# Eight-core transformer stack: the scan stage from logarithms with x handed over features first, and the local attention of two layers as one pipeline with its products

## The edit

In the scan stage x comes from the host with features on rows (`xT`), is loaded as bf16 straight into `xb`, and once more in f32 into `xr` near the end of the stage. `W_aiv` is laid out by tile on the host. Sigmoids, root and quotients become exponents: with e = exp(-z), log a is -log(1 + e), and running sums of logarithms replace running products, by one scan over 2048 elements that a mask restarts at each chunk. Buffers come in two sets, taken from `xr`, and VectorE does tile j-1's states between tile j's clamp and exponent. In the local layers one block of 16 steps holds products, norms, rotation and attention: step s makes q and k of a pair of heads for 512 tokens and one tile of v, while the scores of step s-2 and the values of step s-3 run. Scores have keys on the partitions, so the exponential's output is the operand of the values' product as it stands; its bias is one bound from the norms' scales, and masks are multiplied into it in bf16. Sums of the rows come from a product with ones. Working buffers lie in `xr[4:8]`, which is spilled to memory before the first product and read back in the output projection.

```diff
+                q.wait_ge(h_done, 7)
+                for k in range(4):
+                    q.dma_start(out=xr[k][:], in_=dram["xT"][128 * k:128 * (k + 1), :]).then_inc(c.x_lo, 16)
+                q.wait_ge(h_done, 8)
+                for k in range(4, 8):
+                    q.dma_start(out=xr[k][:], in_=dram["xT"][128 * k:128 * (k + 1), :]).then_inc(c.x_hi, 16)
...
+                load_w(0)
+                for nb in range(NB):
+                    q.dma_start(out=c.XB[:].rearrange("p (d t) -> p d t", d=8)[:, :, blk(nb)],
+                                in_=bass.AP(dram["xT"].tensor, 512 * nb, [[T, 128], [128 * T, 8], [1, 512]])).then_inc(x_in[nb], 16)
...
+                    q.wait_ge(wav_in[j % 2], 16 * (j // 2 + 1))
+                    for kind, h in z_order(j):
+                        n = 2 * j + h
+                        if kind == "v":
...
+                def exp_a(j, h):
+                    q.wait_ge(za_mm, 2 * j + h + 1)
+                    if j >= 2 and h == 0:
+                        q.wait_ge(h_done, j - 1)
...
+                def logs(j):
+                    b = bufs(j)
+                    q.wait_ge(clamped, j + 1)
+                    q.activation(out=b[2][:], in_=b[0][:], func=AF.Ln, bias=1.0).then_inc(sp_done)
+                    q.activation(out=b[1][:], in_=b[0][:], func=AF.Square, bias=1.0).then_inc(sq_done)
+                def log_t(j):
+                    b = bufs(j)
+                    q.wait_ge(sq_done, j + 1)
+                    q.activation(out=b[1][:], in_=b[1][:], func=AF.Ln, bias=c.cmisc[:, 3:4]).then_inc(lnt_done)
+                def log_i(j):
+                    b = bufs(j)
+                    q.wait_ge(e_i, 2 * j + 2)
+                    q.activation(out=b[3][:], in_=b[3][:], func=AF.Ln, bias=1.0).then_inc(spi_done)
...
+                def expand(j):
+                    b = bufs(j)
+                    q.wait_ge(g_part, j + 1)
+                    q.activation(out=b[3][:], in_=b[0][:], func=AF.Exp, scale=-1.0).then_inc(d_done)
+                    q.wait_ge(g_done, j + 1)
+                    q.activation(out=b[1][:], in_=b[1][:], func=AF.Exp).then_inc(eg_done)
+                for j in range(NDT):
+                    if j == 0:
+                        q.wait_ge(nbias, 1)
+                        exp_a(0, 0)
+                        exp_i(0, 0)
+                        exp_a(0, 1)
+                        exp_i(0, 1)
+                        logs(0)
+                        log_t(0)
+                        log_i(0)
+                    else:
+                        exp_a(j, 0)
+                        exp_a(j, 1)
+                        logs(j)
+                        log_t(j)
+                        exp_i(j, 0)
+                        exp_i(j, 1)
+                        log_i(j)
+                    chunks(j)
+                    expand(j)
...
+                def clamp(j):
+                    b = bufs(j)
+                    q.wait_ge(e_a, 2 * j + 2)
+                    q.tensor_scalar(out=b[0][:], in0=b[0][:], scalar1=5e-9, scalar2=1e10, op0=OP.max, op1=OP.min).then_inc(clamped)
+                def exponent(j):
+                    b = bufs(j)
+                    q.wait_ge(sp_done, j + 1)
+                    q.wait_ge(sq_done, j + 1)
+                    q.tensor_tensor_scan(out=b[0][:], data0=keep[:], data1=b[2][:], initial=0.0, op0=OP.mult, op1=OP.add)
+                    q.drain()
...
+                    q.tensor_scalar(out=k[:, 32:64], in0=k[:, 0:32], scalar1=LOGMAX, scalar2=None, op0=OP.min)
+                    q.drain()
+                    q.tensor_scalar(out=k[:, 0:32], in0=k[:, 0:32], scalar1=-1.0, scalar2=None, op0=OP.mult).then_inc(lc_done)
+                    q.wait_ge(lnt_done, j + 1)
+                    q.scalar_tensor_tensor(out=b[1][:], in0=b[1][:], scalar=0.5, in1=b[2][:], op0=OP.mult, op1=OP.subtract)
+                    q.wait_ge(spi_done, j + 1)
+                    q.drain()
+                    q.scalar_tensor_tensor(out=b[2][:], in0=b[0][:], scalar=LOGMAX, in1=b[3][:], op0=OP.min, op1=OP.subtract).then_inc(g_part)
+                    q.drain()
+                    q.tensor_tensor(out=b[1][:], in0=b[1][:], in1=b[2][:], op=OP.add).then_inc(g_done)
+                def states(j):
+                    b = bufs(j)
+                    for h in range(2):
+                        q.wait_ge(v_mm, 2 * j + h + 1)
+                        if h == 0:
+                            q.wait_ge(eg_done, j + 1)
+                        q.tensor_tensor(out=half(b[1], h), in0=vs[h], in1=half(b[1], h), op=OP.mult).then_inc(w_done)
+                    q.drain()
+                    q.tensor_tensor_scan(out=b[2][:], data0=keep[:], data1=b[1][:], initial=0.0, op0=OP.mult, op1=OP.add)
+                    q.drain()
+                    q.wait_ge(d_done, j + 1)
+                    q.tensor_tensor(out=FW[:], in0=last(b[3]), in1=last(b[2]), op=OP.mult)
+                    q.drain()
+                    q.wait_ge(c_done, j + 1)
+                    q.tensor_tensor(out=FW[:], in0=FW[:], in1=CC[j % 2][:, 32:64], op=OP.mult)
+                    q.drain()
+                    q.tensor_tensor_scan(out=FW[:], data0=FW[:], data1=FW[:], initial=0.0, op0=OP.add, op1=OP.bypass)
+                    q.drain()
+                    q.tensor_tensor(out=INC[:, 1:32], in0=CC[j % 2][:, 0:31], in1=FW[:, 0:31], op=OP.mult)
+                    q.drain()
+                    q.tensor_tensor(out=b[2][:].rearrange("p (c j) -> p c j", c=32), in0=b[2][:].rearrange("p (c j) -> p c j", c=32),
+                                    in1=bass.AP(INC, 0, [[32, 128], [1, 32], [0, 64]]), op=OP.add)
+                    q.drain()
+                    q.tensor_tensor(out=hb[j][:], in0=b[2][:], in1=b[3][:], op=OP.mult).then_inc(h_done)
+                q.memset(keep[:], 1.0)
+                q.drain()
+                q.memset(bass.AP(keep, 0, [[T, 128], [64, 32]]), 0.0)
+                q.memset(INC[:, 0:1], 0.0)
+                q.wait_ge(ld_done, 16 * n_const)
+                q.tensor_scalar(out=ndb[:], in0=c.dbc[:], scalar1=-1.0, scalar2=None, op0=OP.mult).then_inc(nbias)
...
+                for j in range(NDT + 1):
+                    if j < NDT:
+                        clamp(j)
                     if j:
...
             for do in range(NDT):
                 ps = pm if do % 2 == 0 else pb
                 q.wait_ge(mm_done, do + 1)
+                if x_late and do % 4 == 0:
+                    q.wait_ge(x_late[do // 4], 64)
...
+    def units(a):
+        nb = a // 4
+        if nb == 0:
+            return [(0, [(0, 0, 512)]), (128, [(1, 128, 512)]), (256, [(2, 256, 512)]), (384, [(3, 384, 512)])]
+        k0 = 4 * nb
+        return [(0, [(k0, 0, 512)]), (0, [(k0 - 1, 0, 512)]),
+                (0, [(k0 - 4, 0, 128), (k0 + 1, 128, 512)]),
+                (0, [(k0 - 2, 0, 384), (k0 + 3, 384, 512)]),
+                (0, [(k0 - 3, 0, 256), (k0 + 2, 256, 512)])]
...
+                    q.dma_start(out=dst[:], in_=dram[name]).then_inc(small_in, 16)
+                if L == 0:
+                    for j in range(NDT):
+                        q.dma_start(out=bass.AP(dram["sc_xspill"].tensor, j * 128 * T, [[T, 128], [1, T]]),
+                                    in_=xr[j][:, 0:T]).then_inc(c.x_spill, 16)
+                else:
+                    for j in range(4):
+                        q.dma_start(out=bass.AP(dram["sc_x1"].tensor, j * 128 * T, [[T, 128], [1, T]]),
+                                    in_=xr[4 + j][:, 0:T]).then_inc(spilled, 16)
                 for j in range(NDT):
                     q.dma_start(out=gbc[:, j:j + 1], in_=col(dram["l1f_lng"], L * D + 128 * j)).then_inc(c.lay_in, 16)
...
+                def product(n):
+                    s, side = n // 2, n % 2
+                    nb, d4 = s // 4, s % 4
+                    if nb == 0:
+                        q.wait_ge(w_in[d4], 32)
+                    wait_bank(("qk", n))
+                    for d in range(NDT):
+                        t = q.matmul(acc, w2[side][d4][:, d * 128:(d + 1) * 128], hsh[d][:, blk(nb)],
+                                     start=(d == 0), stop=(d == NDT - 1))
...
+                def norm_and_turn(n):
+                    o = wait_ring(("ss", n))
+                    q.wait_ge(sq, n + 1)
+                    q.matmul(o, onesb[:], sqb[n % 2], start=True, stop=True).then_inc(ss_mm)
+                    o = wait_ring(("rot", n))
+                    q.wait_ge(t12, n + 1)
+                    q.matmul(o, c.identb[:], t1[n % 2], start=True, stop=False)
+                    q.matmul(o, rotm[:], t2[n % 2], start=False, stop=True).then_inc(rot)
+                def scores(a, i):
+                    n = n_before(a) + i
+                    d4 = a % 4
+                    if i == 0:
+                        q.wait_ge(qk_out, 2 * a + 2)
+                    if n >= 2:
+                        q.wait_ge(p_exp, n - 1)
+                    o = S[n % 2]
```

(157 more changed lines are left out.)

717 lines of the change are left out of this document (272 added, 445 removed).

## The computation

```python
aiv = x @ W_aiv                                     # (2048, 3072) per core
a_proj, i_proj, v = jnp.split(aiv, 3, axis=-1)
a = sigmoid(a_proj + decay_bias)
s = sqrt(maximum(1.0 - a * a, 1e-08)) * (sigmoid(i_proj) * v)
# _chunked_scan(a, s), in chunks of 64 tokens:
cum_decay = exp(cumsum(log(maximum(a, 1e-10)), axis=2))
intra = cum_decay * cumsum(s / maximum(cum_decay, 1e-10), axis=2)
# the same once more over the 32 chunk totals gives incoming_state
h = intra + cum_decay * incoming_state
x = layernorm(x + h @ W_mix + b_mix)
# ... a ternary product, full attention with relative positions, layernorms ...
for l in range(2):                                  # 8 heads of 64, window 512
    q, k, v = split(shift_token(x) @ wqkv[l])
    q, k = l2norm(q) * qs[l], l2norm(k) * ksc[l]
    q, k = rotary_xpos(q, k)
    sim = einsum('bhwid,bhwjd->bhwij', 8.0 * q, k)
    mask = (i < j) | (i > j + 512)
    o = softmax(where(mask, -max, sim)) @ v
    x = x + o @ wo[l]
    # ... shift, layernorm, gated GELU feed-forward with its residual ...
```

## Baseline

| what | value |
|---|---|
| time, median of 3 (lowest to highest) | 5603.65 us (5505.44 to 5709.4) |
| the profiled execution: span of its slowest core | 5525.0 us |
| spans of all cores in it | 5486.1 to 5525.0 us |
| TensorE matmuls busy | 3612.3 us (65%) |
| VectorE busy | 2274.4 us (41%) |
| ScalarE busy | 1249.0 us (23%) |
| scan stage's products, first to last start | 83.5 to 558.2 us |
| attention of the two layers: mask products, first to last start | 2992.1 to 4608.5 us |

### Profiler output for the unedited kernel

One profiled execution on the slowest core, in us unless ns is written; L12 is line 12 of the kernel. 1 busy time (PEld: TensorE's weight loads), 2 busy tenths in 40 slices (PEclk: granted clock), 3 DMA queues, 4 the chain that ended last, 5 costly groups with the idle time before them and its releaser, 6 DMA issues. The chain is left out here.

```text
span 5525.0 us, 50177 instructions; the slowest of 8 cores (5486.1 to 5525.0 us)
## 1 busy us (share of the span) xinstructions
PE 3612.3 (65%) x16755; PEld 1578.7 (29%) x16755; DVE 2274.4 (41%) x3164; ACT 1249.0 (23%) x1705; POOL 410.2 (7%) x462
## 2 busy tenths in 40 slices
PE   4333641723978888858367775599867776399963
PEld 2111200201334444422112442244312443144311
DVE  4776555551344444432633334411243334511126
ACT  2111000001346666640113330011022431011000
POOL 0000000020000000000210000010110000011001
PEclk9666765866988898879666556799967556699976
DMA  5110001014145555540210000343310000243311
GB/s 96 12 12 6 0 0 8 0 13 99 77 112 145 133 155 134 143 115 3 39 61 1 1 1 8 31 39 28 48 17 0 1 1 8 22 39 32 31 61 61
DMA packets 361873, 247.67 MB, mean 45 GB/s; under 512 B 233068, under 2 KB 336365, under 8 KB 356221
## 3 DMA queue, kind: packets, MB, share of 16 engines
q0 software_dynamic: 178720, 88.95, 12.3%
q1 hardware_dynamic: 182910, 155.52, 9.9%
HBM read 218.64 MB, written 86.58 MB: 55 GB/s over the span
## 5 line engine op out<-in xcount | busy, mean ns | idle before, releaser
L1054 ACT ACTIVATE xb<-pm 128x1024 bf16<-128x1024 f32 x512 | 506.7, 1022 | 163.3 <-PE pm L914 85.8
L1561 DVE TENSOR_REDUCE l_mn<-pm 128x1 f32<-128x640 f32 (+4 forms) x256 | 189.6, 741 | 448.0 <-PE pm L1511 443.4
L150 PE MATMUL pm<-xb,wj 128*128 128x512 bf16 x512 | 139.4, 440 | 282.8 <-ACT U L168 260.4
L1603 ACT ACTIVATE l_Pb<-pm,l_mn 128x640 bf16<-128x640 f32 (+4 forms) x256 | 186.0, 727 | 401.2 <-DVE l_mn L1561 396.8
L1518 PE MATMUL pb<-identb,l_Pb 128*128 128x128 bf16 x1120 | 164.2, 306 | 156.9 <-ACT l_PT L1611 97.9
L914 PE MATMUL pm<-Qs,KL 65*128 65x512 bf16 (+3 forms) x640 | 204.9, 380 | 84.6 <-ACT Pn L1047 84.2
L1788 PE MATMUL pm<-xb,l_w1b 128*128 128x512 bf16 (+1 forms) x704 | 182.7, 382 | 109.4 <-DMA l_w1b<-l1f_w 109.4
L346 ACT ACT_TABLE_LOAD x4 | 5.1, 1283 | 1101.6 <-DVE ln1rowB L332 388.8
L623 PE MATMUL pm<-xb,w 128*128 128x512 bf16 x512 | 125.3, 389 | 150.9 <-DMA bmc<-b_out 84.3
L912 PE MATMUL pm<-Qs,KR 65*128 65x512 bf16 (+3 forms) x576 | 185.2, 382 | 17.6 <-ACT Pn L1047 17.2
L1788 PE MATMUL pm<-l_u,l_w1b 128*128 128x512 bf16 (+1 forms) x704 | 182.3, 382 | 0.0
(11 more groups left out here) (358 smaller groups left out, 6984.4 us busy)
## 6 DMA issues: line engine op xcount, KB each, us to landing
sc_qre<-qst SPq DMA_DIRECT2D x128, 256.0 KB, 4.4
xr<-sc_qre SPq DMA_DIRECT2D x64, 512.0 KB, 4.6
l_w1b<-l1f_w POOLq DMA_DIRECT2D x84, 256.0 KB, 4.2
sc_e<-Pn SPq DMA_DIRECT2D x64, 256.0 KB, 2.8
xr<-sc_zi POOLq DMA_DIRECT2D x32, 512.0 KB, 6.7
sc_xspill<-xr SPq DMA_DIRECT2D x12, 1024.0 KB, 12.9
l_w2s<-l1f_w POOLq DMA_DIRECT2D x16, 672.0 KB, 7.0
xin<-x SPq DMA_DIRECT2D x16, 512.0 KB, 3.7
```

The costliest lines, as they stand in the source:

```text
L150: t = q.matmul(ps[:, blk(nb)], w[:, qi * D + d * 128:qi * D + (d + 1) * 128], xb[d][:, blk(nb)], start=(d == 0), stop=(d == NDT - 1))
L1054: q.activation(out=a_tile(g, 2 * u, 0, 1024), in_=SB[n % 2], func=AF.Exp).then_inc(p_exp)
L1561: q.tensor_reduce(out=mn[:, n % 4:n % 4 + 1].rearrange("p (a o) -> p a o", a=1), in_=S[n % 2][:, 0:w].rearrange("p (a j) -> p a j", a=1), ...
L1603: q.activation(out=Pb[n % 3][:, 0:w], in_=S[n % 2][:, 0:w], func=AF.Exp, scale=-1.0, bias=mn[:, n % 4:n % 4 + 1]).then_inc(p_exp)
```

## Timing with the edit

Run time went down by 17.2%.

The changed kernel is faster: 0.828 of the time before (95% interval 0.824 to 0.831). The medians over six executions each are 4751.5 us and 5635.3 us. The rows of after come from core 5, at 4568.5 us.

The account below looks back on a forecast made before the run. VectorE's chain was taken to bound the scan stage, and serial products and attention the layers. Savings of 230 and 470 us made 700: 4,904 from 5,604, 4,825 from the profiled 5,525; forecast 4,850 us, range 4,650 to 5,080.

Parts of the forecast that it names:

- VectorE's chain of passes: Old scan stage: VectorE's passes in sequence set some 65 us for each of eight feature tiles.
- the new tile: Changed scan stage: 28 us of VectorE and a 4 us link over ScalarE, taken as 36 us a tile.
- a margin for half-clock products: New scan tile, taken at 36 us: TensorE's 96 products need 21 us at full clock and 41 at half.
- Interleaving tile j's exponent with tile j-1's states: Scan stage: overlapping neighbouring tiles, counted within the 230 us saved there, with no size of its own.
- The frame around the tiles: Scan stage: 75 us of loading and 25 of tail, added to 288 us of tiles, make 390 against 622.
- 60 full-width matmuls a step: Local layers, step of sixteen: 13 us at full clock, 26 at half, taken as 18, so 320 a layer.
- the spill: Head of each local layer: TensorE waits for the residual's write-out, some 40 us in the first, 20 in the second.
- The return of the residual: Output projection of each local layer: waits for the residual to be read back, 15 us each.
- 235 twice: Two local layers: net saving of about 235 us each, 470 in all.
- The feared case: Layers: single product bank and in-order queues expose every exchange at half clock, 40 us a step, 5,500 us total; no separate chance.

## Review

### Why the direction was right and the saving too small

**What made the kernel faster.** The new scan stage gave 312 us and the two local layers 645 us of some 950. With the new scan stage alone in the old kernel 309 us came and the layers stayed at 635 and 631 us, so the parts add up. Of the scan stage's gain 273 us lie in its eight tiles of features, 64.7 us each before and 30.6 us after: in a tile VectorE's work fell from 46.6 to 25.3 us, a reciprocal of 13.0 us being the largest part that went, and its waits for other engines from 16.8 to 4.1 us. In the layers most of the gain is work and order that went, not overlap. Taken from the old kernel, the row minimum is worth 82 us a layer (634 to 551.5 us), and the transposes of the exponentials with their copies 88 us more (to 463.7 us). The waiting loop in the old block of products is worth 74 to 88 us (630 to 542 us at best), by calling the scaling ahead of the rotation. These sum to 244 to 258 of the 316 and 329 us a layer, if they add. Taking the changed kernel's products and attention apart again gives 42 us of it back (318 to 361 and 301 to 343 us). The rest, some 15 to 45 us, was not isolated; wider products and mask matmuls that went are in it. The granted clock, 0.86 in the layers in place of 0.71 for the old products and 0.51 for the old attention, is in all of these: with the scaling called first it rose from 0.67 to 0.83, and the shorter matmuls were 34 of the 84 us that the block of products lost.

**The scan stage: the tile was near, the old tile was misread, the frame too long.** The forecast said that VectorE's chain of passes sets the old tile's 65 us. The trace shows 46.6 us of work in it and 16.8 us of waits, 13.3 of them for the product of v, which waits for ScalarE's sigmoid and so for the one set of buffers. The forecast gave no term to these waits. For the new tile it summed 28 us of VectorE and 4 us for ScalarE and then took 36 us, with a margin for half-clock products. The tile took 30.6 us, of which one wait of 4.1 us for ScalarE. The margin was not needed, since the 96 products fit beside VectorE at a mean clock of 0.83. Interleaving tile j's exponent with tile j-1's states, which the forecast counted as part of the gain, is worth 2 us a tile: with the tiles in turn a tile took 32.6 us. So most of the waits went by something else, and the second set of buffers, which lets the next tile's products and exponentials run ahead, is the likely reason; no run shows it alone. The frame around the tiles, 75 us of loading and 25 of tail, was the larger miss: the first product started at 16.6 us and the first long scan at 45 to 65 us, since loading overlaps the first tile, and the stage ended at 298 us in place of 390. Of those 92 us, 43 are the tiles (8 times 5.4) and the rest the frame.

ScalarE's side of the tile needs no table load. In the whole new scan stage it loads one table, 1.28 us, for 24 logarithms, 56 exponentials and 8 squares; the old one, which alternates sigmoid and square root, loaded 15 in its tiles. The Trainium skill's page "ScalarE: Activation LUTs", section "Table sets: the hidden batching unit", says that one set holds both exponential and logarithm; by that rule there is no load between them, and the trace agrees.

**The layers: the mechanisms were right, the step was mis-sized.** The forecast took 60 full-width matmuls a step, 13 us at full and 26 at half clock, and chose 18 us, 320 us a layer with ends. Measured from one division of sums to the next (2520.5 to 2727.3 us over fifteen of them) a step takes 13.8 us, and the layer from its first product to the output projection 265 us. Two things were missed. The clock was 0.86 and not near the middle of its levels. And the matmuls of the two heads of a pair run side by side: the sixteen matmuls of one values' product, 5120 columns in all, took 1.1 us at the 2.4 GHz level, half of what 5120 columns would need one after the other. The values and the sums of the rows are 20 of the 60; at half price the step is some 10.8 us at full clock in place of 13, an estimate from 465 matmuls of 512 columns in 100 us of feed-forward.

```profile
2597.69 0.44 PE L1481 MATMUL pm<-xr,hb 64*128 64x512 bf16 x2
2598.06 1.28 PE L1495 MATMUL pb<-xr,l_V 128*64 128x512 bf16 x16
2599.18 1.25 PE L1502 MATMUL pb<-xr,l_ones 128*64 128x512 bf16 x16
2600.36 1.04 PE L1450 MATMUL pb<-xb,l_u 128*128 128x512 bf16 x4
```

These lines are TensorE of the changed kernel in order of time; L1495 and L1502 start 1.1 us apart, with sixteen matmuls between, and the eight full products from L1450 on take 1.8 us for 4096 columns.

**The costs ahead of and behind the pipeline: near.** The forecast charged the spill with 40 and 20 us. TensorE stood for 50 and 34 us at the head of the layers, 34 and 22 us more than the 16 and 11 before. The return of the residual was charged with 15 us at each output projection. No wait for it shows there: from its first product to the feed-forward's the changed kernel took 174 us, as before. What shows is a later start of that first product, whose weights were waited for 20.1 us in place of 9.2, and this lies within the 265 us. The forecast's own terms (261 and 356 us before, less 320, less 40 or 20, less 15) make 242 and 262 us, and it went on with 235 twice, 34 us too few in all. From 242 to the 318 us that the first layer saved on core 5, 55 us are the pipeline, 6 the spill and 15 the return.

**The sum.** The forecast was 700 us and 4,850 us. Some 950 us came. The median of all six executions, 4751 us, lies in the range that was given, but in part by luck: the two fastest, 4553 and 4568 us, from which the saving is read, lie below its lower end of 4,650. The error is one of size in three terms: 82 us in the scan stage (312 where 230 was forecast), 81 and 94 us in the two layers. The feared case, every exchange exposed in a single product bank at 40 us a step, did not come: the waits that name it are small in 265 us.

```profile
engine line waited for: us in total, times, longest us
...
PE pb L1467 <- DVE hb L1629: 32.8, 14, 2.6
PE pb L1495 <- DVE xr L1640: 6.5, 6, 2.4
PE pm L1481 <- ACT xr L1576: 6.1, 5, 2.1
PE pb L1450 <- ACT xr L1544: 3.6, 3, 2.1
```

In these waits of TensorE in the first layer (us in total, times, longest), L1450 is the product waiting for its bank, 3.6 us; the largest is the rotation waiting for a slot in the ring of two small banks, 32.8 us, until VectorE has scaled the tile before (L1629). The line left out is the wait ahead of the layer's first product.

### What to carry to other kernels

Follow one unit of a slow block around its loop before counting busy time: a call placed behind another in one in-order queue cost 2.6 us of every 7.0 here, and exchanging the two gave 74 to 88 us a layer with the same instructions, a good third of it because TensorE's clock rose with it. Count the waits in the old loop as a term of their own: 13.3 of 64.7 us a tile of the old scan stage were a wait behind one set of buffers. Choose the layout in which the exponential's output is the next product's operand, and an exponent's bias that needs no look at the scores: minimum and transposes were 170 of 634 us. When a stage is replaced, estimate it by the new longest queue with its one wait, and let loading overlap the first unit; a margin for the clock, a frame around the stage, and the full price for matmuls on half of the array made the forecast a quarter too small.

### What the runs showed of the hardware

- TensorE's records can leave no gap while its clock stays at the 1.2 GHz level. With minimum and transposes gone, the old attention held it busy 150.00 of 150 us at a granted clock of 0.50, with 1037 matmuls of 65 to 384 columns on 128 or 64 rows; in the changed kernel with products and attention apart, products of 512 columns alone, busy 27.2 of 32.5 us, ran at 1.00, and the attention behind them, busy 28.2 of 42.5 us, at 0.68. The Trainium skill's page "TensorE: Matmul & The Clock Gate", section "Part 1: The HAM clock gate", ties the level to how busy the array has recently been; if gapless records meant a busy array, those 150 us would run at the upper level, and they do not. But the records say more than the array does: the 1221 columns of a unit of 1.47 us need some 1.0 us at that level (an estimate from 465 matmuls of 512 columns in 100 us at full clock). Which property of these matmuls holds the clock down was not isolated.
- Matmuls that write different halves of the output partitions overlap: 5120 columns for the values took 1.1 us at full clock, where one after the other they need 2.15 us (the same estimate). Those that read different halves of the rows overlap less: two of 512 columns for the scores took 0.37 us, where 0.43 would be needed.
- A plain add of two f32 tiles of 512 columns took 1.42 us on VectorE, where a pass over 2048 takes 2.29 us, in the block where GpSimd multiplies at the same time (in one tile the multiplication runs from 2855.07 to 2856.22 us, the add from 2855.38 to 2856.77 us). The Trainium skill's page "SBUF — State Buffer", section "Who interferes with whom", says that a VectorE operation with two inputs in SBUF contends with a GpSimd one that reads there; the trace agrees in that the add, begun second, ends 0.55 us after GpSimd's multiplication does. No run took that multiplication away.
- Long scans cost 2.16 ns an element (4.42 us for 2048), and 32 of 64 elements 2.9 ns (5.9 us).
